# Softmax attentions: shifted scores in two bursts of two groups, copy and maxima reordered, late variances on GpSimd

## What was changed

The shifted scores of a sequence are issued as two bursts, groups 0 and 1 and then groups 2 and 3, where they were one burst with all four groups interleaved; from step 2 on the scores of groups 2 and 3 of the next sequence stand between the bursts, where they stood ahead of the one burst. The maxima are written in pairs (0, 1) and (2, 3), both ahead of the mix, where group 3 came behind it. ScalarE copies the mix behind the fourth exponential, where it did so behind the third. The variances of groups 4 to 10 of the 12 in this part are worked out on GpSimd with eight small operations, where VectorE did it with six.

```diff
+    def late(vg):
+        return GROUPS <= vg < FF + GROUPS - 1
+
     def gpsimd(pool):
+        def spread_of(vg, seqs):
+            st, dev, var = core.stats[:, seqs, :], core.dev[:, seqs], core.var[:, seqs]
+            mean, half, count = core.mean[:, seqs, 0], core.neg_half[:, seqs], 8 * (vg - GROUPS)
+            pool.wait_ge(stat, Q * (vg + 1))
+            pool.tensor_tensor(dev, st[:, :, 1], st[:, :, 4], ALU.subtract).then_inc(spread, 1)
+            pool.tensor_tensor(var, st[:, :, 2], st[:, :, 5], ALU.add).then_inc(spread, 1)
+            pool.tensor_tensor(mean, st[:, :, 1], st[:, :, 4], ALU.add).then_inc(spread, 1)
+            pool.wait_ge(spread, count + 2)
+            pool.tensor_tensor(dev, dev, half, ALU.mult).then_inc(spread, 1)
+            pool.tensor_tensor(var, var, m.inv_d[:, :], ALU.mult).then_inc(spread, 1)
+            pool.wait_ge(spread, count + 4)
+            pool.tensor_tensor(dev, dev, dev, ALU.mult).then_inc(spread, 1)
+            pool.tensor_tensor(m.neg_mean[:, seqs], mean, half, ALU.mult).then_inc(spread, 1)
+            pool.wait_ge(spread, count + 7)
+            pool.tensor_tensor(var, var, dev, ALU.add).then_inc(spread, 1)
+            pool.wait_ge(spread, count + 8)
+
         def inverse(vg):
             seqs = slice(Q * (vg % GROUPS), Q * (vg % GROUPS) + Q)
-            pool.wait_ge(varied, 6 * (vg + 1))
+            if late(vg):
+                spread_of(vg, seqs)
+            else:
+                pool.wait_ge(varied, 6 * (vg + 1 if vg < GROUPS else GROUPS + 1))
...
     def scalar(act):
...
             for g in range(G):
                 if i < V:
                     exps(i, g)
-                if g == 2 and i >= 1:
-                    copy_mix(i)
+            if i >= 1:
+                copy_mix(i)
...
     def vector(dve):
...
-            if var_at(i) is not None:
+            if var_at(i) is not None and not late(var_at(i)):
                 vary(var_at(i))
...
     def tensor(pe):
...
-        def shifted_scores(s):
+        def shifted_scores(s, pair):
             for j in range(J):
-                for g in range(G):
+                for g in (2 * pair, 2 * pair + 1):
                     mm = pe.matmul(bank_t[g][:, j * T:(j + 1) * T], keys(s, g)[:, j, :], queries(s, g),
...
         for i in range(V):
+            shifted_scores(i, 0)
             if i >= 2:
                 scores(i + 1, 1)
-            shifted_scores(i)
+            shifted_scores(i, 1)
             if i < 2:
                 scores(i + 1, 1)
             if i >= 1:
...
-            maxima(i + 1, (0, 1, 2))
+            maxima(i + 1, (0, 1))
             if i in round_at:
                 fill(round_at[i])
+            maxima(i + 1, (2, 3))
             if i >= 1:
                 mix(i)
-            maxima(i + 1, (3,))
```

More of the change, by code:

```diff
@@ L136, in __init__ @@
         self.neg_mean = sb("at_neg_mean", [T, B])
+        self.inv_d = sb("at_inv_d", [T, Q])
         self.shift = sb("at_shift", [T, B])
@@ L186, in __init__ @@
             "x_done folded bias_folded bias_out bias_back down_turned down_copied ff_normed ff_turned nT_copied "
-            "col_made biased up_done gelu_done down_done ff_done ff_stat")
+            "col_made biased up_done gelu_done down_done ff_done ff_stat spread")
         self.stage_in = core.sems("at", " ".join(f"stage_in{i}" for i in range(STAGES)))
@@ L192, in __init__ @@
                 (out_in, 32), (decay_in, 16), (lin_in, 48), (ctx_in, 32), (k_ctx_in, 16), (up_in, 16), (down_in, 16),
-                (bias_in, 48), (small_in, 48), (made, 4), (zeroed, 3)]
+                (bias_in, 48), (small_in, 48), (made, 5), (zeroed, 3)]
         ends += [(s, 32) for s in self.stage_in]
@@ L218, in attention @@
      x_done, folded, bias_folded, bias_out, bias_back, down_turned, down_copied, ff_normed, ff_turned, nT_copied,
-     col_made, biased, up_done, gelu_done, down_done, ff_done, ff_stat) = sems.at
+     col_made, biased, up_done, gelu_done, down_done, ff_done, ff_stat, spread) = sems.at
     x_in, stage_in = (x_in0, x_in1, x_in2, x_in3), sems.stage_in
@@ L382, in gpsimd @@
         pool.memset(core.ones[:, :], 1.0).then_inc(made, 1)
+        pool.memset(m.inv_d[:, :], 1.0 / D).then_inc(made, 1)
         pool.wait_ge(ident_in, 16)
         pool.tensor_copy(core.ident_b[:, :], core.ident[:, :]).then_inc(made, 1)
-        pool.wait_ge(made, 4)
+        pool.wait_ge(made, 5)
         inverse(0)
@@ L537, in vary @@
             mean = core.mean[:, seqs, 0]
+            count = 6 * min(vg, GROUPS)
             dve.wait_ge(stat, Q * (vg + 1))
@@ L541, in vary @@
             dve.tensor_tensor(var, st[:, :, 2], st[:, :, 5], ALU.add).then_inc(varied, 1)
-            dve.wait_ge(varied, 6 * vg + 3)
+            dve.wait_ge(varied, count + 3)
             if vg == 0:
@@ L547, in vary @@
                 .then_inc(varied, 1)
-            dve.wait_ge(varied, 6 * vg + 5)
+            dve.wait_ge(varied, count + 5)
             dve.scalar_tensor_tensor(out=var, in0=var, scalar=1.0 / D, in1=dev, op0=ALU.mult, op1=ALU.add)\
@@ L798, in tensor @@
         pe.wait_ge(copied, Q)
-        pe.wait_ge(made, 4)
+        pe.wait_ge(made, 5)
         maxima(0, range(G))
```

## The computation

```python
x = x + _L0_attn_ref(_layernorm(x), mask, Wq, Wk, Wv, Wout)       # n + softmax(q k^T / sqrt(8)) v Wout, n = layernorm(x)
x = x + _L0_xattn_ref(_layernorm(x), ctx_1024, ctx_1024, w_out, b_out)
x = x + _L0_ffn_ref(_layernorm(x), ...)                           # butterfly feed-forward
x = x + _L1_attn_ref(_layernorm(x), ...)                          # linear attention
x = x + _L1_xattn_ref(_layernorm(x), ctx_1024, ctx_1024, ...)     # correlation
x = x + _L1_ffn_ref(_layernorm(x), ...)                           # experts
```

## Where the time went without the edit

| | |
|---|---|
| median of 3 runs | 518.6 us (518.51 to 526.0) |
| the profiled execution's own time | 518.93 us |
| its span in the trace | 517.0 us |
| PE busy | 443.5 us (86%) |
| DVE busy | 352.3 us (68%) |
| ACT busy | 249.1 us (48%) |
| POOL busy | 231.2 us (45%) |
| chain that ended last | PE 67%, DVE 22%, issue 4%, DMA 3% |
| first attention, shifted scores (L710) | start 22.4 to 98.6 us |
| second attention, shifted scores (L710) | start 102.2 to 170.8 us |

### Its profile

The page is one execution under the profiler, slowest core; times in us unless marked ns, Lnnn a source line. Parts: engine busy times, 40 slices in busy tenths (PEclk is TensorE's granted clock), DMA queues, the critical chain, the costliest instruction groups (busy, mean ns, idle before and its releaser), DMA issues.

```text
span 517.0 us, 14259 instructions
## 1 busy us (share of the span) xinstructions
PE 443.5 (86%) x5904; PEld 358.0 (69%) x5904; DVE 352.3 (68%) x894; ACT 249.1 (48%) x534; POOL 231.2 (45%) x261
## 2 busy tenths in 40 slices
PE   2799999999999899899999999895795864999950
PEld 1467778888777676788888888785685643676630
DVE  5656768777888645477777778797896888653114
ACT  4767666667664633666665666353122000444520
POOL 3636667789990443233011113246641102757630
PEclk9799999999999999999999999997798695799995
DMA  7993051220000030030000000000070200234407
GB/s 201 379 369 111 3 165 46 81 84 3 3 3 3 3 107 1 2 99 1 3 1 1 3 2 2 17 28 0 0 247 1 88 2 8 48 116 132 129 25 243
DMA packets 26807, 35.66 MB, mean 69 GB/s; under 512 B 5292, under 2 KB 18808, under 8 KB 26488
## 3 DMA queue, kind: packets, MB, share of 16 engines
q1 hardware_dynamic: 23720, 30.48, 18.0%
q0 software_dynamic: 1280, 2.71, 2.0%
q10 hardware_dynamic: 1744, 1.58, 0.9%
HBM read 29.17 MB, written 5.58 MB: 67 GB/s over the span
## 4 chain that ended last, share of the span: by engine, by line
PE 67%; DVE 22%; issue 4%; DMA 3%; ACT 2%; POOL 1%; SPq 1%; DVEq 0%; ACTq 0%; POOLq 0%
PE bank L1395 9%; PE bank L704 6%; PE bank L710 5%; PE bank L1971 5%; PE bank L730 5%; PE bank L691 4%; PE bank L1963 3%; PE bank L1439 3%; PE bank L785 3%; PE bank L1426 3%; PE bank L1458 3%; PE bank L1468 3%; PE bank L773 2%; DVE at_nmax L554 2%; PE bank L1447 2%
## 5 line engine op out<-in xcount | busy, mean ns | idle before, releaser
L554 DVE TENSOR_REDUCE at_nmax<-bank 128x4 bf16<-128x512 f32 x128 | 82.2, 684 | 29.3 <-PE bank L691 29.3
L473 ACT ACTIVATE at_p<-bank 128x512 f32<-128x512 f32 x128 | 70.5, 607 | 40.3 <-PE bank L710 40.3
L1253 POOL TENSOR_TENSOR li_yT<-li_yT,li_inv 128x512 f32<-128x512 f32 x16 | 20.3, 1268 | 91.7 <-DVE li_inv L1114 91.7
L1802 POOL DMA_INDIRECT mo_rows<-mo_table,mo_src_row x20 | 23.2, 1158 | 43.0 <-DVE mo_dst_row L2136 38.1
L704 PE MATMUL bank<-ident_b,at_nmax 128*128 128x128 bf16 x512 | 40.5, 223 | 0.6 <-ACT at_p L473 0.4
L704 PEld LDWEIGHTS bank<-ident_b,at_nmax 128*128 128x128 bf16 x512 | 32.0, 99 | 10.0 <-ACT at_p L473 7.8
L730 PE MATMUL bank<-at_p,at_v 128*32 128x128 f32 x1024 | 34.6, 276 | 0.5 <-DVE at_o L562 0.5
L154 PE MATMUL bank<-ident_b 128*128 128x128 bf16 x320 | 30.0, 262 | 3.8 <-DVE au_pick L1217 2.0
L1971 PE MATMUL bank<-mo_w,mo_h 128*128 128x128 f32 (+1 forms) x192 | 32.7, 291 | 0.3
L1971 PEld LDWEIGHTS bank<-mo_w,mo_h 128*128 128x128 f32 (+1 forms) x192 | 22.8, 168 | 11.9 <-issue 6.9
L332 POOL TENSOR_TENSOR at_k_j<-at_kT,at_mask 128x512 f32<-128x512 f32 x16 | 16.6, 1039 | 28.4 <-PE bank L710 25.4
(11 more groups left out here) (281 smaller groups left out, 1186.9 us busy)
## 6 DMA issues: line engine op xcount, KB each, us to landing
fo_w<-in_up_stages SPq DMA_DIRECT2D x9, 512.0 KB, 9.9
fo_w<-in_down_stages SPq DMA_DIRECT2D x9, 512.0 KB, 5.1
at_k_ctx<-in_ctx_heads SPq DMA_DIRECT2D x1, 4096.0 KB, 21.5
mo_w<-in_L_ffn_W SPq DMA_DIRECT2D x16, 256.0 KB, 3.2
mo_planes<-mo_zeros SPq DMA_DIRECT2D x1, 2048.0 KB, 7.6
mo_table<-mo_n SPq DMA_DIRECT2D x1, 1088.0 KB, 4.0
x<-in_x SPq DMA_DIRECT2D x4, 256.0 KB, 3.5
au_ctx<-in_ctx SPq DMA_DIRECT2D x4, 256.0 KB, 3.4
```

Of the source, the lines that this page charges most:

```text
L473: act.activation(m.p[:, s % 2, J * g:J * g + J, :], bank_t[g][:, :].rearrange("p (j t) -> p j t", j=J), ACT.Exp, scale=scale).then_inc(exp ...
L554: dve.tensor_reduce(m.nmax[:, s % 2, J * g:J * g + J], bank_s[g % 2][:, :].rearrange("p (j t) -> p j t", j=J), AX.X, ALU.max, negate=True) ...
L1802: pool.indirect_dma_start(out=rows[:, pair, tile, :], out_offset=None, in_=table, in_offset=bass.IndirectOffsetOnAxis(ap=src_row[:, pair, ...
```

## Measured

Slower: a run takes 2.4% more time than it did.

The changed kernel takes 532.76 us (median of 4 runs, 532.14 to 533.96), the kernel before 519.35 beside it: a ratio of 1.0238, 95% interval 1.0194 to 1.0282. The profiled execution has a span of 530.3 us, 13.3 more than before.

The account below looks back on a forecast made before the run. The prediction took TensorE to bound the kernel where the change acts: 518.6 us + 16 for the split bursts - 4 for the variances = 530.6, so 530 us, between 516 and 543.

Parts of the forecast that it names:

- TensorE sets the pace, ScalarE and VectorE have slack: Second attention: the 4.27 us chain per sequence is all TensorE; earlier exponentials, later mix copy and paired maxima move unawaited work.
- 0.5 to 0.6 us a step: Shifted scores on TensorE: two bursts cost 0.85 us more, less 0.3 for hidden scores; about 16 us over 30 sequences.
- The scores between the bursts hide under the end of the first, less 0.3: Scores of groups 2 and 3 (0.31 us) use rows the first burst leaves free, so 0.3 us comes off each sequence.
- The strongest way to the other side: queues deep enough that the bursts overlap: Row-group queues let the second burst start during the first; TensorE's work stays 4.27 us, total 515 us; no separate chance given.
- 3 to 4 us back from the variances on GpSimd: TensorE waits of about 1.2 us behind VectorE's variances go away; at most 3 to 4 us return, POOL having room.

Follow-up runs that it names:

- the scores ahead: Changed kernel with the next scores of groups 2 and 3 put ahead of both bursts, which then follow each other directly: 532.87 us, ratio 1.0205.
- the scores in the middle: Changed kernel with heads 0 and 1 of all four groups, then the next scores of groups 2 and 3, then heads 2 and 3: 521.26 us, one run.
- the half bursts: Changed kernel with the next scores ahead and the pairs of groups changing after two heads instead of four: 519.23 us, ratio 0.9977.

## Afterwards

### Why the prediction was nearly right, and where its reasoning failed

The prediction said 530 us, slower by 2%; the change took 532.76 where the kernel before took 519.35 (ratio 1.0238, interval 1.0194 to 1.0282).

The main cause is the order of the shifted scores on TensorE. The products are the same, and TensorE sets the pace of both attentions, but four groups that take turns pass in 0.91 us and two bursts of two groups, with the next scores between them, need with those scores 1.78 us where 1.22 did before. That is 0.56 us in each step (4.83 us, not 4.27), about 17 us in 30 steps. Against that TensorE's holes from 22 us to the end of the second attention went from 4.5 us to 0.5, and the whole took 13.4 us more. With the one burst put back and all else of the change kept, the step was 4.29 us and the kernel 0.994 of the one before (517.97 us beside 521.0); with the two bursts alone it took 1.029 of it (536.18 us).

- **TensorE sets the pace, ScalarE and VectorE have slack.** Right. The step's parts in the chain are TensorE's alone before and after, and with only the earlier exponentials, the later copy of the mix, the maxima in pairs and the variances changed, the kernel was 3.0 us faster. The exception is the time after a variance, which the prediction priced by itself.
- **0.5 to 0.6 us a step.** The size was right, 0.56, but both terms behind it were wrong, and it was luck that their errors cancelled. The prediction took two groups abreast as half the rate, 0.85 us more for two bursts. Put one directly behind the other they cost only 0.44 more (1.35 us, not 0.91), since the second starts while the first is still under way.
- **The scores between the bursts hide under the end of the first, less 0.3.** This step failed outright. In the chain they took 0.31 us ahead of the bursts and 0.43 between them; in the middle of one burst of four groups they also cost 0.11 us more than ahead of it. The starts of the records show what was overlooked. Ahead of the burst the scores were not alone: they and the first shifted scores, of the other two groups, both begin at 161.75 us. Put between the bursts, they begin 0.57 us behind the first burst's start (170.55 and 169.98 us), and the second burst, of groups 2 and 3, wants the very rows that they use. That this is why it comes later still is argued, not shown. So the sum is 0.44 + 0.12 = 0.56, and not 0.85 - 0.3 = 0.55.
- **The strongest way to the other side: queues deep enough that the bursts overlap.** Half of it is true. With the pairs of groups changing after two heads, so that each 32 rows get two products in a row, the shifted scores passed in 0.91 us and the kernel took 0.9977 of the time before; with four products for the same rows in a row the overlap is partial. Worst is group after group: 2.44 us for the same 16 products, and 567.33 us in all beside 522.0 (one run each). So two products in a row for the same rows pass without loss and four do not.
- **3 to 4 us back from the variances on GpSimd.** The size was near, and the reason is only in part borne out. The holes of 2.6 us in the second attention did go. Where one burst of four groups was kept, TensorE was busy 66.41 us of 66.50 in the second attention, and the rest of the change brought 3.0 us in all. But with the bursts alone and the variances still on VectorE, TensorE had no holes there either, and the second attention took 74.8 us, as against 74.7 with the variances moved. So in the change itself nothing of the term can be credited to the move alone. Two things can have closed the holes there, and no run separates them. The longer step gives VectorE more time. And the product of 1.17 us, which the prediction took for a part of the variance, is not its usual price: twice it ran beside an addition on GpSimd and ended with it, otherwise it took 0.16 us and the hole behind it was 0.13 us, not 1.2. With the bursts alone it met no such addition, by luck of the timing; for the variances that moved to GpSimd there is no such product on VectorE any more.

The Trainium skill bears on the order. "TensorEngine Tiling (Array Packing)", section "Key Properties", says that tiles operate independently and can load weights and multiply in parallel; the trace agrees: 16 float32 products of four groups pass in 0.91 us, where a lone float32 product (the output product) takes 0.22. "TensorE: Matmul & The Clock Gate", section "The mechanism", says that matmuls start and end in program order with no reordering; the 2.44 us of the order by groups, with the same products on the same rows, agree with that.

The first attention lost 8.5 us up to the start of the second. From the third sequence on it is 7.3 us (34.06 to 102.22 us before, 35.26 to 110.73 after), which is 14 x 0.56 = 7.8 less 0.4 of holes that went. The other 1.2 us were lost ahead of that, in the first two sequences. There the two bursts follow each other directly, and the first shifted scores take 2.74 us in the chain, not 1.77; the granted clock from 22 to 30 us was 0.60 in that trace and 0.82 before, and no run separates the bursts from the clock there.

Two things stay open. How the wait is made inside the engine is inferred from the orders and not seen in a record. And each group has its own PSUM bank besides its own 32 rows, so that four products in a row share both; no run tells whether the rows or the bank hold the next ones up.

### What to carry to other kernels

Small float32 products that use 32 rows of the array each run fully side by side only if the program's order spreads them: in this kernel changing the rows after at most two products was enough, and after four it was not. Count the pieces of the chain for one step before and after. Reordering that serves an engine with slack is paid on the engine that sets the pace. Before a hole on the pacing engine is credited to one part of a change, ask whether another part closes it anyway, by making the step longer or by keeping two engines' operations from meeting, and look whether the operation behind the hole took its usual time.

### What the runs showed of the hardware

- For the same 16 float32 products of 32 rows (two records each), by the number that a group sends in a row: one with four groups in turn 0.91 us, two with two groups in turn also 0.91, four with two groups in turn 1.35, four with one group at a time 2.44. An estimate from these: a group's eight records last 8 x 0.11 = 0.88 us (half of the 0.22 of one product each), and the next group was held back 0.44 or 0.51 of it, so some three to four records for the same group can be under way or waiting before the next one blocks what stands behind it.
- Two bf16 scores, which begin together with the first float32 products when they stand ahead of the burst, take 0.31 us of the chain there. Between two bursts they take 0.43 and in the middle of one 0.42, and begin 0.57 us behind the start of the products ahead of them.
- The small product for the negative mean on VectorE took 1.18 and 1.17 us in the kernel before, both times beside an addition on GpSimd with which it ended, and 0.16 in its ten other turns. Other operations of VectorE, such as the division (0.26 and 0.29 us) and the sum into x (0.28), ran beside the same kind of addition at their usual length; what makes the difference was not tested.
- In the trace with one burst put back there is a wait of 1.95 us in TensorE's chain at 40.7 us that the profile puts down to no engine or DMA, and behind it the granted clock falls (0.66 on average from 43 to 48 us): two turns take 0.43 us, the time of the 1.2 GHz level, where at 2.4 GHz they take 0.22. The traces of the bursts alone, of the scores ahead and of the scores in the middle have one as well (1.58, 2.06 and 1.95 us). The traces of the changed kernel, the kernel before and the half bursts have none. It is part of the scatter of some us within one kernel, and its cause is open.

```profile
39.90 0.79 PE bank L757 x24
40.69 1.95 issue
42.64 0.43 PE bank L757 x8
...
46.05 0.43 PE bank L769 x2
```
